# Four PSUM banks for each of two matmul phases, and waits placed four blocks later

**Trace summary.** One profiled execution on the slowest core, in us unless ns is written; L12 is line 12 of the kernel. 1 busy time (PEld: TensorE's weight loads), 2 busy tenths in 40 slices (PEclk: granted clock), 3 DMA queues, 4 the chain that ended last, 5 costly groups with the idle time before them and its releaser, 6 DMA issues.

```text
span 4078.4 us, 33417 instructions; the slowest of 8 cores (4039.8 to 4078.4 us)
## 1 busy us (share of the span) xinstructions
PE 1987.2 (49%) x10624; PEld 984.2 (24%) x10624; DVE 1584.3 (39%) x3175; ACT 945.7 (23%) x2925; POOL 29.9 (1%) x60
## 2 busy tenths in 40 slices
PE   0010112766766676767676766245566332433333
PEld 0000001222222222222222222233334211212221
DVE  4555555455454545454545454412211112121111
ACT  0111112333333333333333332000000023221111
POOL 0000000000000000000000000000000100000000
PEclk9999999888888888888888888557858765655555
DMA  1111111000000000000000000420000220004443
GB/s 41 56 52 56 52 57 42 26 13 26 26 26 15 24 26 26 23 17 26 26 24 16 26 21 20 106 46 21 16 16 11 48 40 0 0 13 137 142 145 141
DMA packets 62580, 168.28 MB, mean 41 GB/s; under 512 B 9923, under 2 KB 10179, under 8 KB 62408
## 3 DMA queue, kind: packets, MB, share of 16 engines
q1 hardware_dynamic: 54344, 151.47, 11.4%
q0 software_dynamic: 8064, 14.68, 2.3%
HBM read 138.84 MB, written 41.94 MB: 44 GB/s over the span
## 4 chain that ended last, share of the span: by engine, by line
PE 36%; DVE 23%; ACT 15%; DMA 13%; issue 7%; DVEq 2%; SPq 2%; POOL 1%; ACTq 0%; POOLq 0%
PE psB L572 11%; PE psA L525 7%; ACT hqT_t L363 4%; DMA gp<-g_s 4%; PE psB L851 4%; DVE tb L338 4%; DVE amx L317 4%; PE psB L865 4%; DMA wstg<-wproj 3%; PE psB L354 3%; DMA wstg<-wfc 3%; ACT hb_t L543 2%; DVE ib L341 2%; DVE hq_t L343 2%; DVE wqb L343 2%
## 5 line engine op out<-in xcount | busy, mean ns | idle before, releaser
L572 PE MATMUL psB<-WpjqT,hqT_t 128*128 128x512 bf16 x2048 | 592.4, 455 | 220.2 <-ACT hqT_t L363 220.2
L525 PE MATMUL psA<-WfcqT,xqT_t 128*128 128x512 bf16 x2048 | 505.7, 404 | 54.1 <-ACT xqT_t L363 54.1
L317 DVE TENSOR_REDUCE amx<-hb_t 128x32 f32<-128x1024 f32 x128 | 156.1, 1220 | 789.1 <-ACT hb_t L543 789.1
L363 ACT CAST hqT_t<-psB 128x128 bf16<-128x128 f32 x1024 | 186.2, 303 | 962.3 <-PE psB L354 962.3
L572 PEld LDWEIGHTS psB<-WpjqT,hqT_t 128*128 128x128 bf16 x2048 | 222.5, 113 | 554.6 <-issue 418.0
L354 PE MATMUL psB<-I128b_sb,wqb 128*128 128x128 bf16 x512 | 64.7, 306 | 597.0 <-DVE wqb L343 597.0
L525 PEld LDWEIGHTS psA<-WfcqT,xqT_t 128*128 128x128 bf16 x2048 | 203.3, 103 | 336.8 <-issue 143.1
L354 PE MATMUL psB<-I128b_sb,hq_t 128*128 128x128 bf16 x1024 | 102.1, 259 | 294.7 <-DVE hq_t L343 294.7
L354 PEld LDWEIGHTS psB<-I128b_sb,wqb 128*128 128x128 bf16 x512 | 49.5, 137 | 612.0 <-issue 612.0
L317 DVE TENSOR_REDUCE amx<-wstg 128x32 f32<-128x1024 f32 x64 | 78.1, 1220 | 250.3 <-DMA wstg<-wproj 128.1
L1124 DVE TENSOR_TENSOR ub<-psB,gp 128x1024 f32<-128x1024 f32 x32 | 39.2, 1225 | 331.4 <-PE psB L1118 331.4
(11 more groups left out here) (122 smaller groups left out, 2509.6 us busy)
## 6 DMA issues: line engine op xcount, KB each, us to landing
wstg<-wfc SPq DMA_DIRECT2D x32, 512.0 KB, 3.5
wstg<-wproj SPq DMA_DIRECT2D x32, 512.0 KB, 3.7
xt<-x SPq DMA_DIRECT2D x32, 512.0 KB, 4.2
g_s<-g_t SPq DMA_DIRECT2D x32, 512.0 KB, 2.9
xnbp<-xnb_s SPq DMA_DIRECT2D x64, 256.0 KB, 2.6
xp<-x SPq DMA_DIRECT2D x32, 512.0 KB, 4.8
gp<-g_s SPq DMA_DIRECT2D x32, 512.0 KB, 5.3
out<-ob SPq DMA_DIRECT2D x32, 512.0 KB, 3.0
```

The lines of the kernel that those rows point to most:

```text
L317: b.plain("vector", lambda e: e.tensor_reduce(qv["a"], qv["src3"], axis=AX.X, op=AluOpType.max, apply_absolute_value=True))
L363: b.plain("scalar", lambda e, o=dst_views[blk], s=s: e.copy(o, s))
L525: st=(K == 0): e.matmul(o, l, r, start=st, stop=False))
L572: st=st: e.matmul(o, l, r, start=st, stop=False))
```

**Old kernel.**

| what | value |
|---|---|
| time, median of 2 runs | 4076.87 us (4064.41 to 4089.33) |
| profiled execution, its own time | 4080.11 us |
| its span on the slowest core (core 7) | 4078.4 us |
| spans of the 8 cores | 4039.8 to 4078.4 us |
| PE busy, of the whole span | 1987.2 us (49%) |
| DVE busy | 1584.3 us (39%) |
| ACT busy | 945.7 us (23%) |
| convolution stage, about 2684 to 3232 us | 548 us |
| PE busy in it | 325.64 us |
| DVE, ACT busy in it | 95.68, 47.89 us |

**Task.**

```python
def _causal_conv(x, dw, pw):
    B, nc, L, D = x.shape
    xc = x.reshape(B * nc, L, D).transpose(0, 2, 1)
    xp = jnp.pad(xc, ((0, 0), (0, 0), (KS - 1, 0)))
    y = jax.lax.conv_general_dilated(xp, dw, ..., feature_group_count=D)   # KS = 7
    y = jax.nn.gelu(y, approximate=False)
    y = jnp.einsum('ncl,oc->nol', y, pw)
    return y.transpose(0, 2, 1).reshape(B, nc, L, D)
...
H_r = _causal_conv(X_high.real, dw_r, pw_r)
H_i = _causal_conv(X_high.imag, dw_i, pw_i)
g = jax.nn.sigmoid(chunks.mean(axis=2) @ gate_w.T)[:, :, None, :]
A_high = jax.lax.complex(H_r * g, H_i * g) + X_high
```

**Change tried.** The convolution blocks go to the four banks of `psA` and the mix blocks to the four banks of `psB`. A block waits for the emptying of the block that used its bank last, four blocks back (for the first four of the second component, in the first component), and no longer for that of the block just before it. At the end of each phase TensorE still waits for the last GELU or the last gate product. The instructions that compute are the same.

```diff
-                pb2 = dblk % 2
+                pb2 = dblk % 4
+                if (comp, dblk - 4) in conv_g:
+                    b.wait("tensor", "S", conv_g[(comp, dblk - 4)])
+                elif (comp - 1, dblk + 4) in conv_g:
+                    b.wait("tensor", "S", conv_g[(comp - 1, dblk + 4)])
...
-                    o = bankB(pb2)[:, 0:GW]
+                    o = bankA(pb2)[:, 0:GW]
...
-                        s=bankB(pb2)[:, 0:GW]: e.activation(o, s, AF.Gelu))
-                sck = b.seal("scalar", "S")
-                b.wait("tensor", "S", sck)
+                        s=bankA(pb2)[:, 0:GW]: e.activation(o, s, AF.Gelu))
+                conv_g[(comp, dblk)] = b.seal("scalar", "S")
+            b.wait("tensor", "S", conv_g.get((comp, 7), 0))
             for od in (range(8) if p2sub >= 5 else range(0)):
-                pb2 = 2 + od % 2
+                pb2 = od % 4
+                if (comp, od - 4) in pw_v:
+                    b.wait("tensor", "V", pw_v[(comp, od - 4)])
+                elif (comp - 1, od + 4) in pw_v:
+                    b.wait("tensor", "V", pw_v[(comp - 1, od + 4)])
...
-                vpw = b.seal("vector", "V")
-                b.wait("tensor", "V", vpw)
+                pw_v[(comp, od)] = b.seal("vector", "V")
+            if (comp, 7) in pw_v:
+                b.wait("tensor", "V", pw_v[(comp, 7)])
```

More of the change, by code:

```diff
@@ L835, in build_program @@
         prev_evac = pair_evac[3]
+        conv_g = {}
+        pw_v = {}
         for comp in (range(2) if p2sub >= 4 else range(0)):
```

**Predicted.** Hand-overs after each block, not either engine, were taken to bound the 548 us of convolution and mix. About 11 us off each of 16 passes (180 us) plus 10 to 30 us by clock gave 3885 us, range 3835 to 3935.

**Outcome.** Change in run time: -5.4%.

The changed kernel takes 3852.74 us (median of 11 runs, 3848.57 to 3883.85) against 4076.74 us (median of 10 runs, 4061.84 to 4095.98): ratio 0.9461, 95% interval [0.9436, 0.9485], 224 us less. The profiled execution of it took 3849.65 us, its slowest core (core 1) a span of 3848.0 us; the 8 cores lie between 3837.1 and 3848.0 us, 11 us apart, where they were 39 us apart before. In some executions of any of these kernels the cores of a die show a lower granted clock and take longer; the ratios leave such runs out, which here concerns one run of 3927.99 us.

What follows compares the result with a forecast made beforehand.

Steps and rivals of the forecast that it cites:

- the hand-over sets the pace: In the convolution and mix phases, neither emptying engine limits; each block waits for the preceding one's emptying, 0.60 to 0.66 us.
- The pace without the waits: Convolution and mix blocks follow at matmul pace; a high-clock pass falls from 24.6 to 13.7 us, 180 us in all.
- What the clock adds: In the convolution and mix phases, a denser TensorE holds the high clock a little longer, adding some 10 to 30 us.
- strongest objection: Denser convolution and mix work is granted the low level throughout: about 3995 us; chance 0.04 for within 2%.

**Why the prediction was right, and which term was too small.**

The kernel went from 4076.74 to 3852.74 us, 224 us less, where 3885 us and a range of 3835 to 3935 us were forecast. The main cause: TensorE no longer waits, after each of 256 blocks of 7 or 8 matmuls, for the engine that empties the block's PSUM bank. That took about 175 us of hand-overs off the path and, because TensorE is now dense, brought it the high clock in all phases but the first convolution phase of each group, another 60 us on the slowest core. The stage shrank from 545.3 to 309.7 us there; the rest of the program was the same to some 5 us.

**That the hand-over sets the pace: right.** The forecast said that neither ScalarE nor VectorE is the limit and that each block started only when the one before it was emptied, 0.60 to 0.66 us later. After the change, ScalarE is idle for 0.35 us between two GELUs of 0.36 us, and TensorE's blocks run without a gap. With the old two banks but the wait two blocks back, the stage took at most 313.7 us on any core: the place of the wait makes the gain, not the number of banks. The Trainium skill (Perfetto Trace Analysis, section Matmuls) says that independent matmul groups should rotate through PSUM banks so that the emptying of one overlaps the next; the traces agree, and also show that rotation alone is not enough: the kernel before rotated through two and waited all the same. The Trainium skill (Perfetto Trace Analysis, section Matmul Optimizations) asks for all 8 banks. The runs agree only faintly: four banks for each phase beat two by about 2 us of 310.

**The pace without the waits: right.** Seven matmuls were to take 0.72 us at the high clock and eight 0.79 us, both taken from durations of overlapping matmuls. A phase of 56 took 5.90 us, or 7 x (5.90 - 0.264) / 55 = 0.72 us for seven; one of 64 took 6.51 us, or 8 x (6.51 - 0.262) / 63 = 0.79 us for eight. A pass of 8 + 8 blocks at the high clock was forecast to go from 24.6 to 13.7 us; it went from 24.93 to 13.98 us, since the hand-overs at the ends of the phases cost a little more than assumed. That gives 16 x (24.93 - 13.98) = 175 us, where 180 us were forecast for an unchanged mix of clock levels. The transforms between the groups stayed at 10.0 us against 10.2 us.

**What the clock adds: mechanism right, size wrong.** The forecast let the mix of clock levels stay, for 180 us, and added 10 to 30 us for a high level held "a little longer". On the slowest core it is some 60 us. Of the 545.3 us before, 16 x 24.93 us are passes at the high level and 7 x 10.2 us transforms; the other 75 us are mostly what the low level cost on that core (its low blocks alone, at their durations, are 71 us longer than high ones). After, only the first convolution phase of each group begins low; the eight of them take 62.2 us together instead of 8 x 5.90 = 47.2 us, so 15 us are left and some 60 us were gained. With the hand-overs kept and four matmuls that nobody needs added after each block, the kernel took 4009.7 us instead of 4075.2 us, the stage 483.4 instead of 545.3 us on the slowest core and its mean granted clock 0.92 instead of 0.73. That run shows that in this stage the clock follows how densely TensorE works, since it adds work and takes none away, and that the level alone is worth some 60 us of the stage on the slowest core.

The term was too small for two reasons. It was guessed as "a little" instead of being worked out, though the forecast's own figures held it: 548 us less 16 passes of 24.6 us and seven transforms of 10.2 us leave 83 us for the low level, and by its strongest objection 40% of the passes ran low, which at 24.0 against 13.7 us each makes 66 us once they run high. And the time is that of the slowest of 8 cores. Before, the stage cost 515.2 to 545.3 us from core to core, in step with its granted clock of 0.81 down to 0.73: a core whose groups happened to stay low made the time of all. In each of seven more executions of that kernel the slowest core was likewise the one with the lowest granted clock, and it was not always the same core. After, the cores lie between 309.7 and 311.8 us. The median core gained 521.6 - 311.3 = 210 us in the stage, so only some 35 us by the clock, the slowest 236 us.

The traces show the level of the first phase plainly. Behind the transforms, with TensorE's matmuls busy for 2.98 of 10.17 us, the convolution began at 1.2 GHz; with hand-overs all its eight blocks could stay there (16.94 us at a granted clock of 0.50), without them it changed to 2.4 GHz within the phase (8.83 us at 0.72). The Trainium skill (TensorE: Matmul & The Clock Gate, section A second HAM failure mode: psum-queue depth-cycling) tells of another kernel in which small idle times between groups of matmuls that cycle through banks make the clock swing between its two levels. The trace agrees in part: both levels occur, with 0.73 as the mean of the stage before and 0.87 after, but on none of the 8 cores did a group of the kernel before fall back to the low level once it had risen, by the durations of its blocks, although the hand-overs of 0.60 to 0.66 us went on. It fell in the transforms, and the hand-overs only kept it from rising soon: 39 of 64 first convolution phases stayed low to their end.

**The strongest objection: did not happen.** By it the denser work would be granted the low level throughout, for about 3995 us. The opposite came: the second component of the second group ran at 1.00 for its whole 13.98 us.

**How the gain splits.** With the convolution's waits moved alone the kernel took 3946.9 us, 128 us less, with the mix's alone 3970.3 us, 105 us less. By hand-overs at the high clock alone the mix would be worth slightly more, 16 x (13.07 - 7.37) = 91 us against 16 x (11.86 - 6.61) = 84 us (phase with its end, before and after). The convolution won by the clock, for its first phase comes right behind the sparse transforms: its change raised the stage's clock to 0.88 or more on every core, while with the mix's change alone 430 of the 512 blocks of the first convolution phases still ran low, as many as before (423).

**What to carry to other kernels.**

Where the engine that does the work stops after each block for the engine that empties it, move the wait to the next use of the same bank; two banks are enough if the emptying with its hand-overs fits into one block, here 0.60 to 0.66 us in blocks of 0.72 to 0.79 us. Size the effect on TensorE's clock as a term of its own: take the time of the stage, subtract the same blocks at their high-clock period and the stage's other work, and what is left is about what the low level cost. On several cores read it on the slowest core, since uneven clock levels are paid there in full.

**What the runs showed of the hardware that was not expected.**

More work on TensorE made the kernel faster: about a thousand matmuls that nobody needs, put where the engine would have stood still, let the stage take 483.2 to 487.3 us on the 8 cores, where it had taken 515.2 to 545.3 us. The kernel went from 4075.2 to 4009.7 us, of which 10 to 27 us, core by core, came ahead of the stage from a cause that is open, and the spread of the cores' spans in the profiled execution from 39 to 14 us. And eight convolution blocks with their hand-overs could stay at the low level for all of 16.94 us, though their matmuls were recorded as busy for 12.10 us of it; in other groups of the same core the same blocks rose after four or six of the eight. A share of busy time did not tell the level here, and the granted clock has to be read beside it.
